# Row tiles normalised in batches of 2, 2 and 4, and the gate units of the first four tiles reordered

### Which function is being tuned?

```python
xn = layernorm(x)
s = silu(xn @ w_gate.T)                       # 1024 x 1376
s = where(|s| is among the row's 688 smallest, 0, s)
s = (s * (xn @ w_up.T)) @ w_down.T            # 1024 x 512
logits = xn @ router_w + router_b             # 16 experts
scores = softmax(logits) + router_bias        # best 2 of 4 groups, best 2 experts in them
y = sum over the 2 experts of score * (silu(xn @ w1 + b1) * (xn @ w2 + b2)) @ w3 + b3
z = shared expert of the same form, width 256
out = x + s * silu(y + z)
```

### Which lines change?

The loads are queued in another order, the second half of the first four tiles is normalised as a batch of its own, and the gate units are put in another order. Before, the order was the last piece of all 8 tiles and then pieces 0 and 1 of each tile in turn. After, it is the last piece of tiles 0 to 3, piece 0 of tiles 0 to 3, the last piece of tiles 4 to 7, piece 1 of tiles 0 to 3, and then pieces 0 and 1 of tiles 4 to 7. ScalarE's program, TensorE's waits and the places of the small matmuls for ranks and gates follow that order.

```diff
--- before.py
+++ after.py
@@ -253,7 +253,11 @@
 
         LAST = NP_ - 1
         assert NP_ == 3
-        GATE_UNITS = [(t, LAST) for t in range(NT)] + [(t, c) for t in range(NT) for c in range(LAST)]
+        GATE_UNITS = [(t, LAST) for t in range(HALF)] + [(t, 0) for t in range(HALF)] + \
+                     [(t, LAST) for t in range(HALF, NT)] + [(t, 1) for t in range(HALF)] + \
+                     [(t, c) for t in range(HALF, NT) for c in range(LAST)]
+        LOGITS_DONE = max(n for n, u in enumerate(GATE_UNITS) if u[1] == LAST) + 1
+        logits_before = lambda n: sum(c == LAST for _, c in GATE_UNITS[:n])
         tile_done = lambda t: max(n for n, u in enumerate(GATE_UNITS) if u[0] == t) + 1
 
         DOWN_BANKS, Z_BANKS = (3, 6), (7, 4)
@@ -283,11 +287,11 @@
                              ).then_inc(x_loaded[n], 16)
 
             load_x(0)
+            load_gate_piece(LAST)
+            sp.dma_start(rw[:], router_w.rearrange("(k p) e -> p k e", p=P)).then_inc(S["rw_loaded"], 16)
             load_x(1)
-            sp.dma_start(rw[:], router_w.rearrange("(k p) e -> p k e", p=P)).then_inc(S["rw_loaded"], 16)
-            load_gate_piece(LAST)
+            load_gate_piece(0)
             load_x(2)
-            load_gate_piece(0)
             sp.dma_start(rb_all[:, 0, :], router_b.broadcast_to([P, E])).then_inc(S["router_loaded"], 16)
             sp.dma_start(rb_all[:, 1, :], router_bias.broadcast_to([P, E])).then_inc(S["router_loaded"], 16)
             load_gate_piece(1)
@@ -547,10 +551,10 @@
                     count_tile(h, i, n_round)
 
 
-            def ln_root(b):
-                act.wait_ge(S["ln_var"], b + 1)
-                nc.scalar.activation(ln[:, 1, b * HALF:(b + 1) * HALF], ln[:, 0, b * HALF:(b + 1) * HALF],
-                                     ACT.Sqrt).then_inc(S["ln_root"], 1)
+            def ln_root(n):
+                a, b = X_PARTS[n]
+                act.wait_ge(S["ln_var"], n + 1)
+                nc.scalar.activation(ln[:, 1, a:b], ln[:, 0, a:b], ACT.Sqrt).then_inc(S["ln_root"], 1)
 
             def transposed_high(t):
                 act.wait_ge(S["xnT_psum"], t + 1)
@@ -563,21 +567,25 @@
             act.wait_ge(gate_w_loaded[LAST], 16)
             for k in range(HC):
                 high_piece(wg_raw, LAST, slice(k, k + 1))
-            for t in range(HALF):
+            for t in range(2):
                 transposed_high(t)
             ln_root(1)
-            silu_gate()
             act.wait_ge(gate_w_loaded[0], 16)
             high_piece(wg_raw, 0)
+            for t in range(2, HALF):
+                transposed_high(t)
             while unit[0] < HALF - 1:
+                silu_gate()
+            ln_root(2)
+            silu_gate()
+            act.wait_ge(gate_w_loaded[1], 16)
+            high_piece(wg_raw, 1)
+            while unit[0] < 2 * HALF - 1:
                 silu_gate()
             for t in range(HALF, NT):
                 transposed_high(t)
-            silu_gate()
-            act.wait_ge(gate_w_loaded[1], 16)
-            high_piece(wg_raw, 1)
-
-            while unit[0] < NT + 1:
+
+            while unit[0] < LOGITS_DONE + 1:
                 silu_gate()
             act.wait_ge(S["exp_in"], 1)
             nc.scalar.activation(ex_t, tmp_t[:], ACT.Exp).then_inc(S["exp_out"], 1)
@@ -590,6 +598,8 @@
             act.wait_ge(S["const_ready"], 11)
             for n in (0, 2):
                 nc.scalar.activation(b3_stack[STACKED[n], :], b3_all, ACT.Copy).then_inc(S["b3_high_ready"], 1)
+            while unit[0] < tile_done(HALF - 1) + 2:
+                silu_gate()
             act.wait_ge(S["gateT_psum"], 1)
             for n in range(2):
                 for q in range(2):
@@ -719,35 +729,42 @@
                                 xnT_high[:, :, t * P:(t + 1) * P].bitcast(F32), ALU.subtract).then_inc(S["xnT_split"], 1)
 
 
-            def normalise(b):
-                for t in range(b * HALF, (b + 1) * HALF):
-                    for n, part in enumerate(X_PARTS):
-                        if part[0] == t:
-                            dve.wait_ge(x_loaded[n], 16)
+            def variance(n):
+                a, b = X_PARTS[n]
+                dve.wait_ge(x_loaded[n], 16)
+                for t in range(a, b):
                     V.bn_stats(stats[:, t, :], x_tiles(t, t + 1)[:, 0, :]).then_inc(S["dve_step"], 1)
-                steps[0] += HALF
+                steps[0] += b - a
                 dve.wait_ge(S["dve_step"], steps[0])
-                for t in range(b * HALF, (b + 1) * HALF):
+                for t in range(a, b):
                     V.bn_aggr(mv[:, t, :], stats[:, t, :]).then_inc(S["dve_step"], 1)
-                steps[0] += HALF
+                steps[0] += b - a
                 dve.wait_ge(S["dve_step"], steps[0])
-                V.tensor_scalar(ln[:, 0, b * HALF:(b + 1) * HALF], mv[:, b * HALF:(b + 1) * HALF, 1], EPS, None,
-                                ALU.add).then_inc(S["ln_var"], 1)
-                var, r, u = (ln[:, q, b * HALF:(b + 1) * HALF] for q in range(3))
-                dve.wait_ge(S["ln_root"], b + 1)
+                V.tensor_scalar(ln[:, 0, a:b], mv[:, a:b, 1], EPS, None, ALU.add).then_inc(S["ln_var"], 1)
+
+            def normalise(n):
+                a, b = X_PARTS[n]
+                var, r, u = (ln[:, q, a:b] for q in range(3))
+                dve.wait_ge(S["ln_root"], n + 1)
                 step(V.reciprocal(r, r))
                 step(V.tensor_tensor(u, r, r, ALU.mult))
                 step(V.tensor_tensor(u, u, var, ALU.mult))
                 step(V.tensor_scalar(u, u, -0.5, 1.5, ALU.mult, ALU.add))
                 step(V.tensor_tensor(r, r, u, ALU.mult))
-                for t in range(b * HALF, (b + 1) * HALF):
+                for t in range(a, b):
                     V.tensor_scalar(xn[:, t, :], x_tiles(t, t + 1)[:, 0, :], mv[:, t, 0:1], ln[:, 1, t:t + 1], ALU.subtract,
                                     ALU.mult).then_inc(S["xn_ready"], 1)
 
+            variance(0)
             normalise(0)
-            for t in range(HALF):
+            variance(1)
+            for t in range(2):
                 transposed_low(t)
             normalise(1)
+            for t in range(2, HALF):
+                transposed_low(t)
+            variance(2)
+            normalise(2)
             for t in range(HALF, NT):
                 transposed_low(t)
 
@@ -1140,10 +1157,13 @@
                                    proj(w_high)[:, k, a:b], proj(w_low)[:, k, a:b], k == 0, k == HC - 1)
                 return ins
 
-            for t in range(HALF):
+            for t in range(2):
                 transpose_rows(t)
             for n, (t, c) in enumerate(GATE_UNITS):
-                if n == HALF:
+                if n == 1:
+                    for later in range(2, HALF):
+                        transpose_rows(later)
+                if n == 2 * HALF:
                     for later in range(HALF, NT):
                         transpose_rows(later)
                 if c == LAST:
@@ -1152,16 +1172,16 @@
                     pe.wait_ge(S["w_split"], 1 + HC + c + 1)
                 if n >= NP_:
                     pe.wait_ge(S["s_ready"], n - NP_ + 1)
-                    if n <= NT:
-                        pe.wait_ge(S["logits_ready"], n - NP_ + 1)
+                    if logits_before(n - NP_ + 1) > logits_before(n - NP_):
+                        pe.wait_ge(S["logits_ready"], logits_before(n - NP_ + 1))
                 project(t, c, bank[n % NP_], by_chunk=(n == 0), router=(c == LAST)).then_inc(S["gate_psum"], 1)
-                if n == NT + HALF:
+                if n == tile_done(HALF - 1) - 1:
 
                     pe.wait_ge(S["picks_ready"], 1)
                     flat = hits[:].rearrange("p t e -> p (t e)")
                     TE.matmul(bank[5][:, P:2 * P], before[:], flat, start=True, stop=True)
                     TE.matmul(bank[5][:, 2 * P:3 * P], ones[:], flat, start=True, stop=True).then_inc(S["rank_ready"], 1)
-                if n == NT + HALF + 1:
+                if n == tile_done(HALF - 1) + 1:
                     pe.wait_ge(S["gates_ready"], 1)
                     for q in range(NT):
                         ins = TE.transpose(bank[6 + q // 4][0:E + 1, (q % 4) * P:(q % 4 + 1) * P], gates[:, q, :], ident[:])
```

### Where does the old version spend its time?

The page is one execution under the profiler, slowest core; times in us unless marked ns, Lnnn a source line. Parts: engine busy times, 40 slices in busy tenths (PEclk is TensorE's granted clock), DMA queues, the critical chain, the costliest instruction groups (busy, mean ns, idle before and its releaser), DMA issues.

```text
span 328.9 us, 4413 instructions
## 1 busy us (share of the span) xinstructions
PE 295.3 (90%) x1476; PEld 244.8 (74%) x1476; DVE 229.6 (70%) x498; ACT 135.8 (41%) x218; POOL 99.7 (30%) x86
## 2 busy tenths in 40 slices
PE   0899999969999699989999798999379999999995
PEld 0889878847888588868878586888158888888883
DVE  4962488999989899698978869848772555423531
ACT  1485735846782400054427687445331222121200
POOL 5537000677365510000006222023981421122000
PEclk9999999997999979999999899899969999999998
DMA  7939920000720520000005989676642632324200
GB/s 245 356 135 322 408 109 0 1 0 2 254 93 0 191 66 0 1 2 0 0 0 149 362 271 367 221 209 191 220 129 86 172 129 82 118 75 128 66 32 32
DMA packets 22167, 42.95 MB, mean 131 GB/s; under 512 B 3313, under 2 KB 5393, under 8 KB 22146
## 3 DMA queue, kind: packets, MB, share of 16 engines
q1 hardware_dynamic: 19010, 34.25, 30.3%
q0 software_dynamic: 3136, 8.43, 8.9%
HBM read 30.07 MB, written 12.61 MB: 130 GB/s over the span
## 4 chain that ended last, share of the span: by engine, by line
PE 48%; DVE 28%; issue 10%; POOL 5%; ACT 4%; DMA 3%; SPq 0%; DVEq 0%; POOLq 0%; ACTq 0%
PE bank L1117 13%; PE bank L1118 13%; PE bank L1119 12%; POOL w_low L472 4%; PE bank L1210 4%; DVE work L874 3%; ACT act_junk L542 2%; PE bank L1252 2%; DMA w<-expert_w 2%; DVE work L909 2%; DVE top L910 2%; PE bank L1219 2%; DVE high L896 2%; DVE spare L842 2%; DVE s L992 1%
## 5 line engine op out<-in xcount | busy, mean ns | idle before, releaser
L1117 PE MATMUL bank<-w_high,xnT_high 128*128 128x512 f32 (+2 forms) x192 | 73.5, 383 | 7.6 <-ACT s L518 2.9
L1118 PE MATMUL bank<-w_low,xnT_high 128*128 128x512 f32 (+2 forms) x192 | 72.8, 379 | 0.0
L1119 PE MATMUL bank<-w_high,xnT_low 128*128 128x512 f32 (+2 forms) x192 | 72.5, 378 | 0.0
L1117 PEld LDWEIGHTS bank<-w_high,xnT_high 128*128 128x128 f32 x192 | 36.7, 191 | 15.4 <-ACT s L518 3.4
L542 ACT ACTIVATE act_junk<-mag_rows,cur 128x1376 bf16<-128x1376 f32 x24 | 34.6, 1442 | 29.3 <-DVE cur L903 22.2
L1118 PEld LDWEIGHTS bank<-w_low,xnT_high 128*128 128x128 f32 x192 | 36.9, 192 | 5.8
L1119 PEld LDWEIGHTS bank<-w_high,xnT_low 128*128 128x128 f32 x192 | 36.9, 192 | 5.8
L1117 PE MATMUL bank<-w_high,sdT_high 128*128 128x512 f32 (+1 forms) x88 | 35.7, 405 | 5.6 <-POOL w_low L472 5.6
L874 DVE TENSOR_SCALAR_CACHE_REDUCE work<-mag_rows,cur 128x1376 bf16<-128x1376 f32 x24 | 39.5, 1645 | 1.3 <-DVE cur L903 0.7
L1210 PEld LDWEIGHTS bank<-xgT,w 128*128 128x128 f32 x256 | 33.2, 205 | 8.2 <-issue 6.3
L1118 PE MATMUL bank<-w_low,sdT_high 128*128 128x512 f32 (+1 forms) x88 | 35.6, 405 | 0.0
(11 more groups left out here) (196 smaller groups left out, 517.4 us busy)
## 6 DMA issues: line engine op xcount, KB each, us to landing
slot_y<-y_sb SPq DMA_DIRECT2D x1, 4096.0 KB, 16.6
w<-expert_w SPq DMA_DIRECT2D x16, 256.0 KB, 3.6
slot_y<-y_sb SPq DMA_DIRECT2D x16, 256.0 KB, 3.1
w<-expert_w SPq DMA_DIRECT2D x6, 512.0 KB, 4.6
s<-w_gate_t SPq DMA_DIRECT2D x2, 1024.0 KB, 11.7
xn_rows<-mag_rows SPq DMA_DIRECT2D x1, 2048.0 KB, 8.5
w_raw<-w_up_t SPq DMA_DIRECT2D x2, 1024.0 KB, 7.2
w_raw<-w_down_t SPq DMA_DIRECT2D x2, 1024.0 KB, 7.5
```

What stands on the lines that cost most here:

```text
L1117: TE.matmul(dst, stat_high, mov_high, start=first, stop=False)
L1118: TE.matmul(dst, stat_high, mov_low, start=False, stop=False)
L1119: return TE.matmul(dst, stat_low, mov_high, start=False, stop=last)
```

### How long did it take before?

| what | value |
|---|---|
| median of three runs | 329.75 us |
| span of the profiled execution | 328.9 us |
| TensorE busy | 295.3 us (90%) |
| VectorE busy | 229.6 us (70%) |
| ScalarE busy | 135.8 us (41%) |
| GpSimd busy | 99.7 us (30%) |

### What happened to the run time?

Slower: a run takes 6.5% more time than it did.

The changed kernel took 352.49 us (median of 4, 348.36 to 354.10) against 329.52 us before (327.04 to 332.31). The ratio is 1.065, with a 95% interval of 1.059 to 1.071: 6.5% slower. The profiled execution took 351.93 us and has a span of 349.8 us, 20.9 us more than the 328.9 us before.

A forecast was written before the change was run, and what follows sets the result against it. It took the kernel, where the change acts, as bound first by the gate weights' load and split, then by VectorE's program. Four units' 10.4 us less 2.7 us gave 7.7 us: 329.75 + 7.7 = 337.5 us, range 333.5 to 341.5.

The forecast's parts named there:

- The side and the path of the loss: Whole kernel: slower because the router's softmax waits behind more gate units; slower by over 2% was given chance 0.60.
- VectorE's chain from there to the search has no slack: Exponential to search start at 68.79 us: a chain of waits on VectorE, so the search moves by the same 7.7 us.
- TensorE only waits longer: TensorE, idle 2.9 us between 62 and 77 us: its early start was to become a longer wait there.
- The four units that now come ahead of the last logits: Router: four full units of 12 matmuls, 2.6 us each, were to delay the exponential by 10.4 us.
- The earlier start: First product: with its weights queued second and a two-tile first batch, at 10.3 us, about 2.7 us earlier.
- The exponential was taken to follow the thirteenth unit: ScalarE: softmax waits for the thirteenth unit's silu in place of the ninth's; exponential 7.7 us later, at about 44.7 us.
- From the exponential to the search the path: VectorE's router chain: the search start was to move by the exponential's 7.7 us, with nothing added.
- From the first count to the first mask: The search: it, the products behind it and the end were all to move by the same 7.7 us.
- the square root's table switches: ScalarE: an additional square root between silus costs table switches, taken to be hidden, with no time added.
- The way to the other side: Search start: slack behind it absorbs the router's delay, leaving only the 2.7 us gain, 327 us; faster by over 2%: 0.06.

### Why was the prediction wrong?

The prediction said 337.5 us (333.5 to 341.5), slower by 7.7 us, and the kernel got slower by 23 us in the median and 20.9 us in the span. The side and the path of the loss were right: the softmax waits for units that used to stand behind it, VectorE's chain from there to the search has no slack, and TensorE only waits longer. What was wrong is the gain subtracted for an earlier start, and the cost on the path beside the four units. The main cause of the outcome is the new order of the units. With that order alone in the kernel before, the exponential of the softmax moved from 37.00 to 49.75 us and the whole took 345.3 us, 4.5% more (2.8 to 6.1%). Moving only the exponential in the changed kernel ahead of one silu and one magnitude, with TensorE's program untouched, moved the exponential, the first count (the start of the search) and the first mask (its close) by 4.4, 4.4 and 4.6 us.

Five terms of the sum were mis-sized:

- The four units that now come ahead of the last logits were put at 10.4 us. They took 11.1 us (25.11 to 36.25 us on TensorE): 0.7 us missing. Of the 60 matmuls in 13.00 us that the unit's price came from, four were short ones of 128 columns.
- The earlier start was put at 2.7 us of gain up to the exponential, on the reading that the first product is bound by the load and split of the gate weights. This step failed most. In the kernel before, the first product came right behind 16 transposes that kept TensorE busy from 9.81 us; in the changed kernel it waited last for VectorE's low part of tile 0, behind the statistics of tiles 2 and 3 and the later load of these. The first product came only 1.4 us earlier, and the second unit 3.7 us later (18.80 against 15.10 us). At the exponential (52.66 against 37.00 us, 15.7 us later) 3.0 us are left for the start when the four units' 11.1 us and the 1.5 us of the next term are taken off; the kernel with the new order alone, 2.9 us earlier there, says the same. Where 2.7 us had been subtracted, 3.0 us were to be added: 5.7 us, the largest miss. The prediction followed tiles 0 and 1 and not tiles 2 and 3. Their load, queued later, let VectorE reach them when GpSimd was about to begin a low part of the weights of 4.58 us, and the second of two instructions of 0.54 us took 4.77 us. With GpSimd's instruction held until they were done, the pair took 1.00 us, the second unit began at 16.66 us and the exponential came 2.15 us earlier. The second unit's other 1.6 us stayed: the first unit ran at half rate (3.84 us in place of 2.1 us), which ate up its earlier start, and 8 transposes (1.3 us) now stand between it and the second.
- The exponential was taken to follow the thirteenth unit as it had followed the ninth. In the new order the thirteenth completes tile 0, and its magnitude (1.5 us) is in ScalarE's program ahead of the exponential. The prediction read the condition in the diff and not the call that the silu makes at a tile's end.
- From the exponential to the search the path was taken as unchanged. GpSimd's low part of the shared weights held a VectorE instruction in both kernels, for 4.30 us on one of 0.72 us before and for 4.69 us on one of 0.29 us after: 0.8 us more.
- From the first count to the first mask it was taken as unchanged too, and took 72.7 us against 68.5. One more instruction of the search was held (4.63 us against its usual 0.17). With GpSimd's low part of the up weights held back so that it ran beside the counts, the stretch took 68.4 us; the whole took 348.2 us, 5.3% over the kernel before (3.7 to 7.0%), too wide to show the 4 us by itself.

These come to 0.7 + 5.7 + 1.5 + 0.8 + 4.2 = 12.9 us, and 7.7 + 12.9 = 20.6 us of the span's 20.9. Up to the exponential the sum closes because the start's term is what was left over.

With three edits at once (the low part held for tiles 2 and 3, the exponential right behind the last logits, and the low part of the up weights moved beside the counts) the kernel took 338.9 us, 2.2% over the kernel before (0.8 to 3.7%), with the exponential still 9.3 us and the first mask 10.0 us late. By the terms above that rest is the four units' 11.1 us and what is left of the slow start, less what the exponential's new place gave back. The loads and batches are no gain by themselves: with the old order they took 337.1 us, 2.0% over (0.8 to 3.2%). In that kernel's trace the second unit began at 19.93 us in place of 15.10 us and ran at half rate, and TensorE then waited 1.7 us for tiles 4 to 7, normalised from 29.21 us in place of 18.89 us.

The prediction named the square root's table switches and took them as hidden. In the changed kernel both switches (1.28 us each, from 23.68 and 25.34 us) ran while TensorE worked on without a gap, so that step held.

The way to the other side that was named, slack behind the search's start and 327 us, did not come about: the 4.4 us by which the first count moved with the exponential were all there at the first mask.

What holds the VectorE instructions is, as these traces have it, that an instruction with two inputs in SBUF, or a scaling of SBUF data into SBUF, which begins during a GpSimd `tensor_tensor` stands until that ends. An instruction with one of its inputs in PSUM (the 128x512 `xnT_low` of 0.7 us), a count that writes its accumulator (1.65 us) and a reduction (0.72 us) ran through it. The Trainium skill, SBUF — State Buffer, section "Who interferes with whom", states the rule: the second port pair is shared by VectorE and GpSimd and is locked for a whole instruction; a VectorE instruction with two SBUF inputs contends with a GpSimd one that reads SBUF, and the form of `tensor_scalar` that also writes its accumulator does not. The trace agrees, with 4.63 us for 0.17 us in the one form and 1.65 us unchanged in the other.

### What carries over to other kernels?

Before units are reordered, list what the longest in-order chain waits for, and count the work that comes to stand ahead of it, calls made at a unit's end too: here 12.6 of the 20.9 us. When a change shifts a VectorE chain against GpSimd's long elementwise instructions, look at which small instructions will fall beside them. Each hit costs up to the whole GpSimd instruction, and a long instruction of a form that is not held is the place to put it. An earlier first product is worth only what the second and third unit can follow; and what it waits for is read from the wait that ends last, here TensorE's own transposes and not the weights.

### What did the runs show of the hardware that had not been expected?

A VectorE instruction over 4 elements per partition took 4.63 us beside a GpSimd one of 4.61 us, and the 128x512 one 4.77 us in place of 0.54.

The first gate unit ran at half rate in the changed kernel. The windows of the changed kernel and of the kernel before over that unit show it; columns are the stretch, its length, the busy times of PE, PEld, DVE, ACT and POOL, the granted clock and the DMA's share and rate:

```profile
11.60:15.50 3.90, 3.84 (x12) 3.77 (x13) 3.73 (x9) 1.79 (x1) 2.30 (x2) 1.00 0.84 308
```

```profile
13.00:15.10 2.10, 2.10 (x15) 2.10 (x14) 1.94 (x4) 0.84 (x2) 1.25 (x2) 1.00 0.89 315
```

Twelve matmuls of 368 columns took 3.84 us, one each 0.31 us, where they took 2.1 us before, one each 0.17 us; 368 columns in 0.31 us are the 1.2 GHz level. The granted clock reads 1.00 in both, but that is no measurement here: the trace's clock record has its first entry at 17.0 us in the changed kernel and at 12.9 us in the kernel before, and the column prints 1.00 ahead of it. In all eight traces TensorE's matmuls run at half rate up to that first entry and at the full rate right behind it. The transposes of the kernel before show it too, 16 of them from 9.81 us and 16 from 21.89 us:

```profile
9.81 3.44 PE L1127 MATMUL bank<-ident,mag_rows 128*128 128x128 f32 x16 [9.81 <-DVE mag_rows L744]
...
21.89 1.91 PE L1127 MATMUL bank<-ident,mag_rows 128*128 128x128 f32 x16
```

So TensorE began at half rate in both kernels. Before, the transposes kept it busy without a gap from 9.81 us, and it was at the full rate when the first product came at 13.01 us. In the changed kernel it ran 8 transposes, stood idle for 1.89 us, and took the whole first unit at half rate. With the new loads and the old order it stayed at half rate until 24.06 us, through the second unit as well. Where the record covers such a stretch, the two agree: with the low part of the up weights held back, the matmuls of 368 columns took 0.31 us each from 19.18 to 22.6 us, behind 2.38 us of idle time and 8 transposes at the full rate, and the granted clock reads 0.52:

```profile
19.20:22.60 3.40, 3.40 (x13) 3.40 (x12) 3.03 (x6) 2.76 (x5) 0.00 (x0) 0.52 0.00 0
```

With tiles 2 and 3 freed early the half rate became visible in the time, since the first unit then ended at 15.36 us with its data for the next long there. The Trainium skill, TensorE: Matmul & The Clock Gate, section "What's actually happening", gives 1.2 GHz as the default level and that of an engine that has been idle; the rates of these rows agree.
